# Two of four batches' expert pairs sorted into slot tiles and computed behind the attention

**Profile.** How to read it: one execution, slowest core, us unless ns; L and a number is a source line. 1 busy time by engine, 2 the same in 40 slices (tenths; PEclk the granted TensorE clock), 3 DMA queues, 4 the chain that set the end, 5 groups by cost and what they waited for, 6 DMA issues and landing times.

```text
span 184.1 us, 4684 instructions
## 1 busy us (share of the span) xinstructions
PE 164.6 (89%) x1777; PEld 136.3 (74%) x1778; DVE 135.9 (74%) x403; ACT 104.4 (57%) x271; POOL 52.1 (28%) x44
## 2 busy tenths in 40 slices
PE   6767869999949999999958999997979999999993
PEld 3446648788728899877746899976858788999892
DVE  2599985474998986773996587675598774888973
ACT  2557457794239885356335786429456493554440
POOL 8169199800199600000099800000010000100000
PEclk9999999999999999999996999999999999999999
DMA  5979999999985400024350330006000000001000
GB/s 155 265 180 221 213 193 218 278 261 238 216 170 123 111 0 4 0 51 104 78 130 4 96 95 0 0 4 142 4 2 4 0 0 4 0 4 30 0 2 28
DMA packets 22566, 16.68 MB, mean 91 GB/s; under 512 B 7304, under 2 KB 21520, under 8 KB 22416
## 3 DMA queue, kind: packets, MB, share of 16 engines
q1 hardware_dynamic: 21952, 15.62, 38.8%
q10 hardware_dynamic: 592, 0.77, 1.3%
HBM read 6.49 MB, written 0.52 MB: 38 GB/s over the span
## 4 chain that ended last, share of the span: by engine, by line
PE 62%; DVE 24%; ACT 6%; issue 4%; DMA 2%; ACTq 1%; DVEq 0%
PE sc L716 16%; PE sc L703 14%; PE sc L616 12%; PE pt L646 7%; PE tile_ps L668 6%; DVE probsT L1006 5%; DVE xn L1030 3%; ACT probs L846 3%; DMA ctxT<-in_ctxT 2%; DVE neg_max L992 2%; PE prep_ps L577 2%; DVE q_mix L976 2%; DVE neg_max L985 1%; DVE q_sb L950 1%; DVE q_mix L970 1%
## 5 line engine op out<-in xcount | busy, mean ns | idle before, releaser
L846 ACT ACTIVATE probs<-sc,neg_max 128x32 f32<-128x32 f32 (+7 forms) x128 | 40.2, 378 | 35.8 <-DVE neg_max L985 19.9
L616 PE MATMUL sc<-windows,q_mix 128*64 128x128 f32 (+7 forms) x512 | 42.3, 305 | 1.2 <-ACT q_mix L811 0.6
L870 ACT ACTIVATE hT<-sc,b_col 128x256 f32<-128x256 f32 x64 | 26.7, 471 | 22.6 <-PE sc L703 22.6
L716 PEld LDWEIGHTS sc<-w,hT 128*128 128x128 f32 x256 | 32.7, 191 | 2.6 <-ACT hT L870 0.7
L716 PE MATMUL sc<-w,hT 128*128 128x128 f32 x256 | 34.3, 277 | 0.2
L616 PEld LDWEIGHTS sc<-windows,q_mix 128*64 128x64 f32 x512 | 27.2, 139 | 9.7 <-issue 4.3
L703 PE MATMUL sc<-xn2T,w 128*128 128x256 f32 x128 | 32.4, 380 | 0.0
L503 POOL TENSOR_TENSOR rstd<-var_eps,minus_half 128x2 f32<-128x2 f32 x4 | 2.8, 705 | 97.0 <-DVE var_eps L1022 97.0
L1006 DVE COPY probsT<-pt 128x512 f32<-128x512 f32 (+3 forms) x45 | 22.3, 495 | 9.6 <-PE pt L646 9.2
L1092 DVE SCALAR_TENSOR_TENSOR x<-sc,gates,x 128x128 f32<-128x128 f32 x64 | 19.5, 346 | 12.5 <-PE sc L716 12.0
L646 PE MATMUL pt<-wide,probs 128*128 128x128 f32 (+3 forms) x172 | 25.6, 282 | 2.3 <-ACT probs L846 2.2
(11 more groups left out here) (104 smaller groups left out, 173.4 us busy)
## 6 DMA issues: line engine op xcount, KB each, us to landing
windows<-kT SPq DMA_DIRECT2D x8, 256.0 KB, 5.6
windows<-kT SPq DMA_DIRECT2D x8, 224.0 KB, 4.8
windows<-kT SPq DMA_DIRECT2D x8, 192.0 KB, 4.1
windows<-in_er SPq DMA_DIRECT2D x2, 672.0 KB, 9.7
windows<-kT SPq DMA_DIRECT2D x8, 160.0 KB, 3.7
windows<-kT SPq DMA_DIRECT2D x8, 128.0 KB, 3.6
w<-in_w SPq DMA_DIRECT2D x1, 1024.0 KB, 10.6
windows<-kT SPq DMA_DIRECT2D x8, 96.0 KB, 3.0
```

Of the source, the lines that this page charges most:

```text
L616: pe.matmul(sc[n % 2][HP * half:HP * (half + 1), g, 0:keys], q_mix[:, b % 2, s, half, group, :, :].rearrange("p h r -> p (h r)"), windows[ ...
L716: mm = pe.matmul(o_ps(b, i % 2)[:, s, :], hT[:, i % HT_BUFS, c, s * P:(s + 1) * P], w2[:, 2 * e + c, :], start=(c == 0), stop=(c == 1))
L846: last = act.activation(probs[:, n % 3, g * pitch(n):g * pitch(n) + keys], sc[n % 2][:, g, 0:keys], ACT.Exp, bias=neg_max[:, n % 4, g:g + 1])
L870: last = act.activation(hT[:, i % HT_BUFS, c, :], h_ps(b, i % 2)[:, c, :], ACT.Relu, bias=b1_col[:, 2 * e + c:2 * e + c + 1])
```

**Starting point.**

| | before |
|---|---|
| median of 3 runs | 186.15 us (185.39 to 187.53) |
| the profiled execution, its own time | 186.08 us |
| its span in the trace | 184.1 us |
| TensorE matmuls busy | 164.6 us (89%) |
| VectorE busy | 135.9 us (74%) |
| ScalarE busy | 104.4 us (57%) |
| GpSimd busy | 52.1 us (28%) |

**Computes.**

```python
B, T, D, H, E = (4, 256, 128, 256, 8); TOP_K = 2        # experts: 128 -> 256 -> 128
x = x + xattn(layernorm(x), ctx, ctx, ...)               # 16 heads of 8, S = 256, causal
xn = layernorm(x)
raw_gate = softmax(einsum('btd,de->bte', xn, gate))
mask = one_hot(top_k(raw_gate, TOP_K).index, E).sum(axis=-2)
g = mask * raw_gate
g = g / maximum(g.sum(-1, keepdims=True), 1e-12)
h = relu(einsum('btd,edh->beth', xn, W1) + b1[None, :, None, :])
expert_out = einsum('beth,ehd->betd', h, W2) + b2[None, :, None, :]
out = x + einsum('bte,betd->btd', g, expert_out)
```

**Modification.** The experts of batches 0 and 1 (512 tokens, 1024 token-expert pairs) are no longer dense and no longer between attention blocks. While the attention runs, VectorE finds for each token its two experts, TensorE counts by two small matmuls which place a pair takes within its expert, and GpSimd scatters the normalised rows to HBM (`xs`), sorted by expert. The pairs fill at most 15 tiles of 128 slots, each with one expert. Each slot tile gets its own copy of its expert's packed weights (128 x 514, 263 KB), loaded with an index that is known only at run time. Behind the last attention block the slot tiles are computed in pairs, stored to HBM (`ys`), gathered back by token with eight indirect transfers and added with their gates. Batches 2 and 3 stay dense, after the slot tiles. The term with `b2` becomes a matmul of the transposed gates with `b2` for each batch. GpSimd's products of queries and masks are issued in smaller pieces (four for each `expand`, eight for each `heads`, before two and two) with a wait between pieces. The second norm's products on VectorE move behind the maxima of their block; the copy of the first key chunk of every last block moves from ScalarE to VectorE.

```diff
...
+ROUTED = 2
+TOKENS = ROUTED * S
+TOP = 2
+SLOT_TILES = (TOP * TOKENS - E) // P + E
+PAIRS = (SLOT_TILES + 1) // 2
+PACK = 2 * HID + 2
...
+def pair_tiles(p):
+    return list(range(2 * p, min(2 * p + 2, SLOT_TILES)))
...
-    return c == 1 or (n >= PER_BATCH and ORDER[n][1] == PER_BATCH - 1)
+    return c == 1
...
-VALUES_AT = {LAST_BLOCK[_u] + 2 - _u % 2 + LAG: _u for _u in range(TILES - 1)}
+VALUES_AT = {LAST_BLOCK[_u] + (1 if _u % 2 else 3) + LAG: _u for _u in range(TILES - 1)}
...
-for _j in range(B):
-    TILE_AT[LAST_BLOCK[2 * _j] + 3 + LAG].append((_j, VALUES_T, 2 * _j))
 for _j in range(B - 1):
-    for _i, _job_step in ((0, (_j, VALUES_T, 2 * _j + 1)), (2, (_j, LN2_T, None)), (3, (_j, GATE, None))):
-        TILE_AT[LAST_BLOCK[2 * _j + 1] + 2 + LAG + _i].append(_job_step)
+    TILE_AT[LAST_BLOCK[2 * _j] + 4 + LAG].append((_j, VALUES_T, 2 * _j))
+    for _i, _job_step in ((0, (_j, VALUES_T, 2 * _j + 1)), (2, (_j, LN2_T, None)), (3, (_j, GATE, None)),
+                          (4, (_j, COUNT, None))):
+        if _job_step[1] != COUNT or _j < ROUTED:
+            TILE_AT[LAST_BLOCK[2 * _j + 1] + 2 + LAG + _i].append(_job_step)
+COUNTED_AT = LAST_BLOCK[2 * ROUTED - 1] + 6 + LAG
...
+        expand_home = q_expand[:, :].rearrange("p s h a c -> p (s h a c)")
...
+        IN_MIX, IN_EXPAND, PER_HALF = 7, 3, 3
+        def weights(i):
+            if i < IN_MIX:
+                return mix_home[:, PACK * i:PACK * (i + 1)]
+            i -= IN_MIX
+            if i < IN_EXPAND:
+                return expand_home[:, PACK * i:PACK * (i + 1)]
+            half, at = divmod(i - IN_EXPAND, PER_HALF)
+            return windows[:, half, PACK * at:PACK * (at + 1)]
...
+                if n == 8:
+                    nothing = zeros[:, 0:512].bitcast(F32).unsqueeze(1).to_broadcast([P, E * TOKENS * D // P // 256, 256])
+                    sp.dma_start(t["xs"].rearrange("(p r) d -> p (r d)", p=P).rearrange("p (r c) -> p r c", c=256),
+                                 nothing).then_inc(slots_cleared, 16)
+                if n in (12, 14):
+                    e0 = E // 2 * (n == 14)
+                    sp.dma_start(packed[:, e0:e0 + E // 2, :],
+                                 t["packed"][e0:e0 + E // 2].rearrange("e p f -> p e f")).then_inc(packed_loaded, 16)
...
+            sp.wait_ge(lane_ready, 1)
+            sp.wait_ge(prep_done, done_count(B - 1, ROWS_3))
+            for i in range(SLOT_TILES):
+                if i == IN_MIX + IN_EXPAND:
+                    sp.wait_ge(scores_done, BLOCKS - 3)
+                lane = sp.value_load(lane_at[0:1, i:i + 1], min_val=0, max_val=E - 1)
+                sp.dma_start(weights(i), t["packed"][bass.ds(lane, 1), :, :].rearrange("e p f -> (e p) f")
+                             ).then_inc(weights_loaded[i // 2], 16)
+            for p in range(PAIRS):
+                sp.wait_ge(slot_out_copied, p + 1)
+                sp.dma_start(*store_operands(p)).then_inc(slots_stored, 16)
...
+            for b in range(ROUTED):
+                sp.wait_ge(combined, 2 * b + 2)
                 store(b)
+            sp.wait_ge(added, 2 * E)
+            store(B - 1)
             sp.wait_ge(stored, 16 * B)
...
-                last.then_inc(expanded, 1)
+                    for h0 in range(0, HALF, HALF // 2):
+                        out, q, mask = expand_operands(s, half, h0, h0 + HALF // 2)
+                        pool.tensor_tensor(out, q, mask, ALU.mult).then_inc(expanded, 1)
+                        pieces[0] += 1
+                        pool.wait_ge(expanded, pieces[0])
...
-                tiles = 2 * b + s
-                pool.tensor_tensor(*heads_operands(b, s, 0, 0, P // ROWS), ALU.mult).then_inc(first_half_ready, 1)
-                pool.wait_ge(first_half_ready, tiles)
-                pool.tensor_tensor(*heads_operands(b, s, 1, 0, P // ROWS), ALU.mult).then_inc(heads_ready, 1)
-                pool.wait_ge(heads_ready, tiles)
+                for i, (half, g0) in enumerate((half, g0) for half in range(2) for g0 in range(0, P // ROWS, 4)):
+                    pool.tensor_tensor(*heads_operands(b, s, half, g0, g0 + 4), ALU.mult).then_inc(heads_ready, 1)
+                    pool.wait_ge(heads_ready, 8 * (2 * b + s - 1) + i + 1)
...
+            def scatter(j):
+                pool.wait_ge(slot_ready, j + 1)
+                if j == 0:
+                    pool.wait_ge(slots_cleared, 16)
+                for u in JOBS[j]:
+                    for k in range(TOP):
+                        pool.indirect_dma_start(t["xs"], bass.IndirectOffsetOnAxis(slot_at[:, u, k:k + 1], 0),
+                                                xn2[:, u, :], None).then_inc(rows_scattered, 16)
+                pool.wait_ge(rows_scattered, 16 * 2 * TOP * (j + 1))
+            def load_slots(p):
+                for i in pair_tiles(p):
+                    pool.indirect_dma_start(slot_rows(i), None, t["xs"],
+                                            bass.IndirectOffsetOnAxis(row_at[:, i:i + 1], 0)
+                                            ).then_inc(slots_loaded[p], 16)
             for b in range(1, B):
                 if b >= 2:
...
                 heads(b, 1)
-            power(B - 2)
...
+                    scatter(b - 2)
+            pool.wait_ge(row_ready, 1)
+            pool.wait_ge(prep_done, done_count(B - 1, ROWS_3))
+            pool.wait_ge(scores_done, (B - 1) * PER_BATCH)
+            for p in range(PAIRS):
+                load_slots(p)
+                if p in (1, PAIRS - 1):
+                    for done in range(p + 1):
+                        pool.wait_ge(slots_loaded[done], 16 * len(pair_tiles(done)))
+                    power(B - 2 + (p > 1))
+            pool.wait_ge(result_ready, 1)
+            pool.wait_ge(slots_stored, 16 * PAIRS)
+            for u in range(2 * ROUTED):
+                for k in range(TOP):
+                    at = TOP * u + k
+                    pool.indirect_dma_start(gathered(u, k), None, t["ys"],
+                                            bass.IndirectOffsetOnAxis(result_at[:, at:at + 1], 0)
+                                            ).then_inc(result_loaded[u], 16)
...
+            def turn_slots(p):
...
+                for s, i in enumerate(pair_tiles(p)):
+                    mm = pe.transpose(slot_x_ps[p % 2][:, P * s:P * (s + 1)], slot_rows(i), ident)
+                mm.then_inc(slots_turned, 1)
+            def slot_hidden(p):
+                pe.wait_ge(slots_copied, p + 1)
+                pe.wait_ge(weights_loaded[p], 16 * len(pair_tiles(p)))
...
+                    for c in range(2):
+                        mm = pe.matmul(h_ps[p % 2][:, s, P * c:P * (c + 1)], weights(i)[:, P * c:P * (c + 1)],
+                                       slots_T[:, p % 2, s, :], start=True, stop=True)
+                mm.then_inc(slot_h_done, 1)
+            def slot_expert(p):
...
+                for s, i in enumerate(pair_tiles(p)):
+                    for c in range(2):
+                        mm = pe.matmul(slot_o_ps[p % 2][:, s, :], hT[:, p % HT_BUFS, s, P * c:P * (c + 1)],
+                                       weights(i)[:, HID + D * c:HID + D * (c + 1)], start=(c == 0), stop=(c == 1))
+                mm.then_inc(slot_out_done, 1)
...
+                    mm = pe.transpose(gate_bank(j)[0:E, 0, P * i:P * (i + 1)], gates[:, u, :], ident)
...
+            def add_bias(j):
...
+                for i in range(len(JOBS[j])):
+                    mm = pe.matmul(gate_bank(j)[:, 0, D * i:D * (i + 1)], gatesT[:, i, :], b2_sb[:, :],
+                                   start=True, stop=True)
+                mm.then_inc(bias_done, 1)
...
-                if n in FFN_AFTER:
-                    ffn(FFN_AFTER.index(n), n)
-            b, j = B - 2, B - 1
-            hidden(b, 0)
-            hidden(b, 1)
...
+            j = B - 1
+            tile(j, VALUES_T, TILES - 2)
+            turn_slots(0)
+            slot_hidden(0)
             turn(BLOCKS - 1)
...
+            turn_slots(1)
+            slot_hidden(1)
             values(TILES - 1)
-            expert(b, 1)
...
+            slot_expert(0)
+            for p in range(2, PAIRS):
+                turn_slots(p)
+                slot_hidden(p)
+                slot_expert(p - 1)
+                if p == 2:
+                    tile(j, VALUES_T, TILES - 1)
+                if p == 5:
+                    tile(j, LN2_T, None)
+                if 2 < p < 3 + 2 * ROUTED:
+                    (turn_gates if p % 2 else add_bias)((p - 3) // 2)
+            hidden(0)
+            slot_expert(PAIRS - 1)
+            hidden(1)
             tile(j, GATE, None)
...
+            turn_gates(ROUTED)
+            expert(0)
+            add_bias(ROUTED)
+            for i in range(1, 2 * E):
+                if i + 1 < 2 * E:
+                    hidden(i + 1)
+                expert(i)
+                if i == 4:
+                    turn_gates(B - 1)
+                if i == 5:
```

(188 more changed lines are left out.)

455 lines of the change are left out of this document (257 added, 198 removed).

**Forecast.** TensorE was taken to bound both places changed. Terms: -28.7 (stages) + 23 (slot pairs) + 2.5 (gates, bias) - 0.7 (bias additions) + 3.5 (routing) - 3 (pieces) - 1 (draining) = -4.4 us, 181.8 us; stated 182.5 us, range 177 to 189 us.

**Effect.** Slower: a run takes 10.8% more time than it did.

The changed kernel takes 207.94 us (median; 205.63 to 209.03) where the kernel before takes 186.14 us: ratio 1.108, interval 1.095 to 1.121. Forecast were 182.5 us and a range of 177 to 189 us. The profiled execution took 205.63 us, span 203.7 us. TensorE's granted clock, 0.991 in the profiled execution before, was 0.925 to 0.957 in these four runs, and the time went with it; the ratio is taken from the two runs at the higher clock alone.

The account below looks back on a forecast made before the run.

Parts of the forecast that it names:

- The stages taken out give back 28.7 us: Between attention blocks: removing two dense expert stages saves 2 x 14.4 = 28.7 us of TensorE time.
- Leaving the stages without draining the pipeline gives back 1 us: At the former expert stages between blocks: no draining and refilling of the pipeline, saving 1 us.
- VectorE's routing work costs 3.5 us of the path: Attention, blocks 22 to 26: about 30 more small VectorE operations net at 0.2 us, 6 us, of which 3.5 us on the path.
- GpSimd's smaller pieces give back 3 us: Attention: GpSimd's long products slow VectorE's norm products; shorter pieces should give back about 3 us over three batches.
- A pair of slot tiles costs 3.0 us, the gates and the bias 2.5 us, together 25.5 us: Behind the last block: 2.2 us TensorE plus 0.8 us copy wait a pair, 23 us for seven and a half; gates, bias 2.5.
- Nothing else at the ends: Around the slot stage: 0 us added before its first product; the rest 0.7 us shorter as VectorE's bias additions leave.
- The strongest way to the other side: Slot stage stalls on indirect loads or weights, or exposes relu: 4.2 us a pair, 32 us, time 191 us; slower 0.21.

**Why the prediction was wrong.**

The main cause: the two dense stages that the change takes out, 28.7 us, were TensorE at work without a gap at full clock, and what came in their place runs with gaps. The attention gave back only 15.8 of the 28.7 us, since TensorE stood in it without a matmul for 27.2 us instead of 16.0 us. Behind the last block's maxima 35.4 us were added (36.6 us before, 72.0 us after). Together that is 19.6 us more in the span, and 21.8 us in the median. The forecast of the span was missed by 24.0 us: 13.4 us in the attention, 10.6 us behind it.

Two sets of edits show it. With the slot tiles' transposes issued one pair earlier and eight products with zeros in TensorE's wait before them, which leave the computation as it is, the kernel went from 207.94 to 195.66 us and the part behind the last maxima from 72.0 to 61.2 us. So 10.8 of the 35.4 us are TensorE's waits and the clock, and 22.8 of the other 24.6 us are matmuls (56.0 us busy there against 33.1 us before). And with the routing table loaded ready made (the pairs go to fixed slots whatever the gates say) and the even tiles' values back in their old place, the attention gave back 25.4 us up to block 26, where the changed kernel had given back 17.1 us, and 20.7 instead of 15.8 us up to the last maxima.

Point by point:

- *The stages taken out give back 28.7 us.* Right as a size of TensorE's work. The step that failed is the one after it, that the attention would otherwise keep its length (forecast: -0.5 us net). It grew by 12.9 us. To make room for the count of pairs, the values of every even tile had moved one block later; they then met the odd tile's values in one bank, and the first full block of each batch lost 3.1, 3.1 and 4.2 us. I had read in the diff that the position moved and given it no price.
- *Leaving the stages without draining the pipeline gives back 1 us.* Right in kind: in the kernel with the ready-made table and the early values the maxima on either side of a former stage came closer by 15.2 and 15.4 us, 0.8 and 1.0 us more than the 14.4 us of each stage.
- *VectorE's routing work costs 3.5 us of the path.* About right: with the routing table loaded ready made the last maxima came 2.9 us earlier. Of the single operations four were underrated (0.5 to 0.7 us beside GpSimd's products instead of 0.2 us).
- *GpSimd's smaller pieces give back 3 us.* Wrong. In the kernel before, the pieces alone changed nothing (187.08 us, ratio 0.999, 0.992 to 1.005). VectorE's norm products did get shorter (those of batch 1 from 2.98 to 1.02 us), and TensorE's 2.7 us of waits for them went; but GpSimd's products for one tile grew from 6.1 to 8.4 us, and TensorE's waits for them from 1.7 to 5.4 us. In the changed kernel, whole products gave 206.03 us with overlapping ranges; what the pieces cost there stays open.
- *A pair of slot tiles costs 3.0 us, the gates and the bias 2.5 us, together 25.5 us.* Measured were 27.6 us, 2.1 us more. The wait for VectorE's copy was counted at 0.8 us a pair and came to 6.3 us over eight pairs, which is 0.8 us each, in part by luck: seven waits were 0.5 to 0.9 us, and one was 1.9 us because VectorE did steps of the attention's late tile first. The 2.2 us of bare TensorE work were right once the copy was ahead. Left out was the clock. TensorE stood still for 1.9 us at the head of the stage, and the clock was at its lower level, 0.50 of full, for some 7 us after; it fell again, to 0.57, in the 4 us after another wait of 1.9 us. In the trace of the ready-made table the same stage with the same waits stayed at full clock and took 28.1 instead of 31.4 us, so the clock cost 3.3 us. The Trainium skill says of such kernels, in "TensorE: Matmul & The Clock Gate", section "HAM oscillation — how this bites in real kernels", that a wait between bursts of matmuls can put the array back to its lower clock, so that the next burst starts slow. The traces here agree that it can: 2.08 us for four products after the wait, 1.16 us where the wait had been filled. They also show that it need not: 1.16 us after the unfilled wait in the trace at full clock. What decides between the two isn't shown.
- *Nothing else at the ends.* The late even tile stands at the head of the last stage, with its wait (3.2 us more there), and the dense part has 4.7 us more than before, where 0.7 us less was forecast: a wait for the transposed gates, and the gates' and bias products of two batches.
- *The strongest way to the other side* named the slot stage at 32 us because of loads, weights or relu. It took 27.6 us (31.4 us with the attention's steps), and no wait for a load, for weights or for relu stood in it.

That the two edits bring the part behind the last maxima to 24.6 us more than before, where the sum had 24.8 us, is luck: a pair costs less there than was forecast, and the ends cost more.

Not tried: a program that keeps the count and still takes the even tiles' values in the earlier block, together with the two edits behind the last block. Of the 12.9 us in the attention, the late values and the routing explain about 8 us, up to block 26; another 3.4 us of the changed kernel's loss stand between blocks 28 and 29, with a wait of 1.4 us for the norm's products and a clock of 0.50 behind it. The rest isn't divided between GpSimd's longer products, the later norm and the clock at 120 to 124 us (0.68).

**What to carry to other kernels.**

Work that is taken from a stretch in which TensorE never waits is worth its full time only if what replaces it never waits either: price the waits and the clock after each wait, not the products alone. Issue the transposes of a new chain one step ahead from the start, and fill a wait of microseconds at its head. When a new step needs a shared bank, look at what it pushes one block back: here the move of old work cost 6.0 us up to block 26, and the new step 2.4 us.

**What the runs showed of the hardware.**

- Four traces have a wait of 1.9 us before the slot stage, entered at full clock. In three TensorE then ran at the lower of its two levels, for some 3 to 10 us; in the fourth it stayed at the upper level. A second such wait was followed by the lower level in one trace of four. With eight matmuls of zeros in the first wait the clock stayed up in the trace, and the slot stage was 4.2 us shorter than without them.
- GpSimd's product of 64x1024 took 1.95 us, and a quarter of it 0.62 us: cut in four it is 2.5 us, and 2.8 us with the waits between.
- A copy of four elements a partition on VectorE (the experts' numbers, batch 0) took 1.72 us beside a whole GpSimd product and 0.40 us beside pieces, in the changed kernel with either. The Trainium skill, "SBUF — State Buffer", section "SBUF: two separate sides", says that the port pair that both engines share is locked for a whole instruction. The shorter pieces shortened this copy, which agrees; in the kernel before they didn't shorten the kernel (ratio 0.999).
- An indirect transfer kept GpSimd 0.95 us and landed after 2.4 to 3.6 us (medians of the groups); 23 of them stood in front of the slot products without a slot product waiting for one. But GpSimd gave a norm's power only behind four of the loads, and in one kernel TensorE waited 3.4 us for what came from it.
